# Graph GRU layer: one-hot edge counting in blocks of six destinations instead of five

### What does this kernel compute?

```python
h = relu(layernorm(x))
for _ in range(5):
    messages = h[dst] @ W_msg.T + b_msg
    agg = segment_sum(messages, src, 3125)
    gi = agg @ W_ih.T + b_ih;  gh = h @ W_hh.T + b_hh      # split into r, z, n
    r = sigmoid(i_r + h_r);  z = sigmoid(i_z + h_z);  n = tanh(i_n + r * h_n)
    h = (1 - z) * n + z * h
out = x + h
```

### What was edited?

Blocks have six `dst` in the same 256 edges: 521 blocks for 625. The first edge tile is compared for all six `dst` (150 columns), the second only for `dst` 2 to 5 of the block (100 columns; the last block keeps 150). Two batches of three blocks form a round with three comparisons: the low keys of both tiles (12 x 128 columns), the high keys of tile 0 (6 x 150), the high keys of tile 1 (6 x 100). Each of 87 rounds waits for the matmuls of the round two before it. The test of completeness moves from the key passes behind the second round and counts what the narrower one-hot can miss. Chunks have 126 rows (the last 101), so tiles of `src` are 504 columns wide (the last 101), and a chunk is seven whole batches; there is one ScalarE copy a batch. Loads and stores of `x`, `out` split off the last chunk.

```diff
-    KC = 125
-    NCH = N // KC
+    KC = 126
+    NCH = (N + KC - 1) // KC
+    ROWS = [min(KC, N - KC * k) for k in range(NCH)]
+    FULL = N // KC
...
-    BLK = 5
-    NB = N // BLK
+    BLK = 6
+    NB = (N + BLK - 1) // BLK
     HB = (N + P - 1) // P
     RS = HB * P
     SHIFT = 7
     CAP = 256
     NS = CAP // P
-    BG = 125
-    NG = NB // BG
+    BG = 105
+    NG = (NB + BG - 1) // BG
+    LOW1 = 2
     SEG = 256
     NSMP = E // SEG
     GRP = KC // BLK
-    BATCH = 4
+    BATCH = 3
     NBAT = (NB + BATCH - 1) // BATCH
-    BLOCKS = [range(BATCH * i, min(BATCH * i + BATCH, NB)) for i in range(NBAT)]
-    PIECES = [[(k, [b for b in blocks if b // GRP == k]) for k in sorted({b // GRP for b in blocks})]
-              for blocks in BLOCKS]
-    STAGED = [sum(len(p) for p in PIECES[:i + 1]) for i in range(NBAT)]
-    LASTBAT = [(GRP * k + GRP - 1) // BATCH for k in range(NCH)]
-    SLOTS = 3
+    PER = GRP // BATCH
+    COUNT = [min(BATCH, NB - BATCH * b) for b in range(NBAT)]
+    LASTBAT = [min(PER * (k + 1), NBAT) - 1 for k in range(NCH)]
+    NQ = (NBAT + 1) // 2
+    QCOUNT = [sum(COUNT[2 * q:2 * q + 2]) for q in range(NQ)]
+    SW = (BLK * HB, (BLK - LOW1) * HB)
+    AT_S0 = 2 * BATCH * NS * P
+    AT_S1 = AT_S0 + 2 * BATCH * SW[0]
+    SLOT = AT_S1 + 2 * BATCH * SW[1]
...
-    B0 = GRP * (NCH - LATE) // BATCH + 1
+    Q0 = 80
...
+        iota = adj[:, NCH * RS - SW[0]:NCH * RS]
+        held = adj[:, (NCH - 1) * RS:(NCH - 1) * RS + SLOT]
+        ahead = adj[:, (NCH - 2) * RS:(NCH - 2) * RS + SLOT]
+        slot = [held if q % 2 == 0 else ahead if q < Q0 else keys[:, 0:SLOT] for q in range(NQ)]
+        assert SLOT + SW[0] <= RS and 2 * RS <= NCH * 2 * H
...
-                nc.vector.tensor_scalar(seg_f[0:BG, g], cl_f[0:BG, g], float(BLK), None, ALU.is_lt, op1=ALU.add,
-                                        accum_out=nlow[0:BG, g:g + 1]).then_inc(dv, 1)
-                nc.vector.tensor_scalar(junk[0:BG, 0:CAP], cl_f[0:BG, g], 0.0, None, ALU.is_lt, op1=ALU.add,
-                                        accum_out=nhigh[0:BG, g:g + 1]).then_inc(dv, 1)
-                chain[0] += 2
-
...
-            def onehots(b):
-
-                if b >= B0 + 2:
-                    v.wait_ge(blocks_done, b - 1)
-                elif b >= SLOTS:
-                    v.wait_ge(blocks_done, b - SLOTS + 1)
-                n = len(BLOCKS[b]) * NS * 2
-                k4 = keys[:, b * OHN * 2:b * OHN * 2 + n * 2].rearrange("p (t o d) -> p t o d", o=1, d=2)
-                i4 = iota[:, :].rearrange("p (o j d) -> p o j d", o=1, d=2)
-                shape = [P, n, P // 2, 2]
-                nc.vector.tensor_tensor(slot[b][:, 0:n].rearrange("p t (j d) -> p t j d", d=2),
-                                        k4.broadcast_to(shape), i4.broadcast_to(shape), ALU.is_equal
-                                        ).then_inc(onehots_ready, 1)
+
+            def count_found():
+
+                nc.vector.tensor_scalar(seg_f[0:BG], cl_f[0:BG], float(BLK), None, ALU.is_lt, op1=ALU.add,
+                                        accum_out=nlow[0:BG, 0:1]).then_inc(dv, 1)
+                nc.vector.tensor_scalar(sk_f[0:BG, :, 0:P], cl_f[0:BG, :, 0:P], 0.0, None, ALU.is_lt, op1=ALU.add,
+                                        accum_out=nhigh[0:BG, 0:1]).then_inc(dv, 1)
+                nc.vector.tensor_scalar(sk_f[0:BG, 0:NG - 1, P:CAP], cl_f[0:BG, 0:NG - 1, P:CAP], float(LOW1), None,
+                                        ALU.is_lt, op1=ALU.add, accum_out=nhigh[0:BG, 1:2]).then_inc(dv, 1)
+                nc.vector.tensor_scalar(ndiff[0:BG, 0:1], blk_f[0:BG, NG - 1:NG], float(BLK * (NB - 1)), float(LOW1),
+                                        ALU.is_lt, op1=ALU.mult).then_inc(dv, 1)
+                chain[0] += 4
+                v.wait_ge(dv, chain[0])
+                link(nc.vector.tensor_scalar(sk_f[0:BG, NG - 1, P:CAP], cl_f[0:BG, NG - 1, P:CAP], ndiff[0:BG, 0:1], None,
+                                             ALU.is_lt, op1=ALU.add, accum_out=nhigh[0:BG, 2:3]))
+                link(nc.vector.tensor_reduce(ndiff[0:BG, 1:2], nhigh[0:BG, 0:3], AX.X, ALU.add))
+                nc.vector.tensor_tensor(nval[0:BG, 0:1], nlow[0:BG, 0:1], ndiff[0:BG, 1:2], ALU.subtract
+                                        ).then_inc(nval_ready, 1)
+
+            def compare(q, at, rows, width, key, low, last=False):
+
+                shape = [P, rows, width // 2, 2]
+                i4 = iota[:, low:low + width].rearrange("p (o j d) -> p o j d", o=1, d=2)
+                ins = nc.vector.tensor_tensor(
+                    slot[q][:, at:at + rows * width].rearrange("p (t j d) -> p t j d", t=rows, d=2),
+                    key.broadcast_to(shape), i4.broadcast_to(shape), ALU.is_equal)
+                if last:
+                    ins.then_inc(onehots_ready, 1)
+
+            def onehots(q):
+
+                if q >= 2:
+                    v.wait_ge(blocks_done, 2 * q - 2)
+                n, b0 = QCOUNT[q], 2 * BATCH * q
+                of = keys5[:, b0:b0 + n]
+                compare(q, 0, n * NS, P, of[:, :, :, 1:2, :].rearrange("p b s w d -> p (b s) w d"), 0)
+                compare(q, AT_S0, n, SW[0], of[:, :, 0, 0:1, :], 0)
+                if q < NQ - 1:
+                    compare(q, AT_S1, n, SW[1], of[:, :, 1, 0:1, :], LOW1 * HB, last=True)
+                else:
+                    compare(q, AT_S1, n - 1, SW[1], of[:, 0:n - 1, 1, 0:1, :], LOW1 * HB)
+                    compare(q, AT_S1 + (n - 1) * SW[1], 1, SW[0], of[:, n - 1:n, 1, 0:1, :], 0, last=True)
 
...
-            for b in range(NBAT):
-                onehots(b)
-                if b - 2 in HI_AFTER:
-                    j = HI_AFTER.index(b - 2)
-                    lo_part(j, j, init_bank[j], featT0)
-                if b == 2 * NT + 2:
+            for q in range(NQ):
+                onehots(q)
+                if q == 1:
+                    count_found()
+                if 2 <= q < NT + 2:
+                    lo_part(q - 2, q - 2, init_bank[q - 2], featT0)
+                if q == NT + 2:
...
-                for k, blocks in PIECES[b]:
-                    if k >= 2 and blocks[0] == GRP * k:
-                        act.wait_ge(adj_turned[k % 2], 16 * (k // 2))
-                    i, i0, n = blocks[0] - BATCH * b, blocks[0] - GRP * k, len(blocks)
-                    to = turn[k % 2].rearrange("p (h l) -> p h l", l=P)[:, :, BLK * i0:BLK * (i0 + n)]
-                    nc.scalar.activation(
-                        to.rearrange("p h (b c) -> p h b c", c=BLK),
-                        blkps[b % 2][:, i:i + n, 0:BLK * HB].rearrange("p b (c h) -> p h b c", h=HB), ACT.Copy
-                    ).then_inc(counts_staged, 1)
+                k, i = b // PER, b % PER
+                if k >= 2 and i == 0:
+                    act.wait_ge(adj_turned[k % 2], 16 * (k // 2))
+                n, at = COUNT[b], BLK * BATCH * i
+                to = turn[k % 2].rearrange("p (h l) -> p h l", l=P)[:, :, at:at + BLK * n]
+                nc.scalar.activation(
+                    to.rearrange("p h (b c) -> p h b c", c=BLK),
+                    blkps[b % 2][:, 0:n, :].rearrange("p b (c h) -> p h b c", h=HB), ACT.Copy
+                ).then_inc(counts_staged, 1)
 
...
-                pe.wait_ge(onehots_ready, b + 1)
+                q = b // 2
+                if b % 2 == 0:
+                    pe.wait_ge(onehots_ready, q + 1)
                 if b >= 2:
-                    pe.wait_ge(counts_staged, STAGED[b - 2])
-                for i in range(len(BLOCKS[b])):
-                    for t in range(NS):
-                        at = (i * NS + t) * 2
-                        last = nc.tensor.matmul(blkps[b % 2][:, i, 0:BLK * HB], slot[b][:, at + 1, :],
-                                                slot[b][:, at, 0:BLK * HB], start=(t == 0), stop=(t == NS - 1),
-                                                skip_group_check=True)
+                    pe.wait_ge(counts_staged, b - 1)
+                for i in range(COUNT[b]):
+                    r = BATCH * (b % 2) + i
+                    final = BATCH * b + i == NB - 1
+                    for t, (at, low) in enumerate(((AT_S0 + r * SW[0], 0),
+                                                   (AT_S1 + r * SW[1], 0 if final else LOW1 * HB))):
+                        last = nc.tensor.matmul(blkps[b % 2][:, i, low:SW[0]],
+                                                slot[q][:, (r * NS + t) * P:(r * NS + t + 1) * P],
+                                                slot[q][:, at:at + SW[0] - low],
+                                                start=(t == 0), stop=(t == NS - 1), skip_group_check=True)
...
-                k, i = (BATCH * b) // GRP - LAG, (BATCH * b) % GRP // BATCH
+                if b == 4:
+                    pe.wait_ge(nval_ready, 1)
+                    nc.tensor.matmul(psX[0:1, 0:1], nval[0:BG, 0:1], onecol[0:BG, 0:1], start=True, stop=True
```

(111 more changed lines are left out.)

29 lines of the change are left out of this document (12 added, 17 removed).

### What did one profiled run look like?

The page is one execution under the profiler, slowest core; times in us unless marked ns, Lnnn a source line. Parts: engine busy times, 40 slices in busy tenths (PEclk is TensorE's granted clock), DMA queues, the critical chain, the costliest instruction groups (busy, mean ns, idle before and its releaser), DMA issues.

```text
span 704.5 us, 8775 instructions
## 1 busy us (share of the span) xinstructions
PE 632.2 (90%) x3573; PEld 322.3 (46%) x3573; DVE 346.7 (49%) x524; ACT 218.6 (31%) x394; POOL 20.9 (3%) x35
## 2 busy tenths in 40 slices
PE   0157788989889999999999999999999999999993
PEld 0144444444444544544445444445444445444452
DVE  5689999999999256212224112225012225012234
ACT  0545555555555354111113111113011123012111
POOL 4420000000000000000000000000000000000000
PEclk9988999999999999999999999999999999999997
DMA  5216765657665402100003100003100003310001
GB/s 140 51 36 101 144 128 98 128 106 139 97 125 110 95 15 45 34 1 0 1 0 60 34 0 0 0 0 66 27 0 0 0 0 74 81 30 15 15 15 50
DMA packets 125297, 36.35 MB, mean 52 GB/s; under 512 B 116772, under 2 KB 124046, under 8 KB 125264
## 3 DMA queue, kind: packets, MB, share of 16 engines
q1 hardware_dynamic: 123344, 33.94, 24.8%
q0 software_dynamic: 1920, 1.94, 1.1%
HBM read 5.58 MB, written 1.60 MB: 10 GB/s over the span
## 4 chain that ended last, share of the span: by engine, by line
PE 67%; DVE 28%; DMA 2%; POOL 1%; issue 1%; ACT 1%; DVEq 0%; ACTq 0%
PE ps L931 37%; DVE adj L545 23%; PE ps L894 4%; PE ps L901 4%; PE ps L895 4%; PE ps L898 4%; PE ps L900 4%; PE ps L897 4%; PE ps L838 3%; DVE work L545 2%; POOL adj L381 1%; PE ps L854 1%; PE ps L811 1%; DVE adj L493 1%; DMA adj<-in_dst_dram,adj 1%
## 5 line engine op out<-in xcount | busy, mean ns | idle before, releaser
L931 PE MATMUL ps<-adj,msgs 125*128 125x500 f16 (+1 forms) x1400 | 269.9, 352 | 0.0
L931 PEld LDWEIGHTS ps<-adj,msgs 125*128 125x128 f16 x1400 | 128.7, 98 | 141.9 <-issue 12.7
L568 DVE SCALAR_TENSOR_TENSOR work<-ps,cols,work 128x500 f32<-128x500 f32 (+1 forms) x35 | 23.8, 681 | 288.1 <-ACT work L722 288.1
L545 DVE TENSOR_TENSOR adj<-work,adj 128x2048 f16<-128x2048 f16 x144 | 164.2, 1207 | 0.0
L706 ACT ACTIVATE msgs<-ps 128x500 f16<-128x500 f32 (+3 forms) x175 | 96.8, 564 | 84.6 <-PE ps L831 81.8
L831 PE MATMUL ps<-adj 128*128 128x125 f16 x1152 | 90.3, 223 | 23.1 <-DVE adj L545 11.9
L831 PEld LDWEIGHTS ps<-adj 128*128 128x128 f16 x1152 | 66.5, 99 | 87.5 <-DVE adj L545 83.9
L732 ACT ACTIVATE work<-ps,cols 128x500 f32<-128x500 f32 (+1 forms) x28 | 17.7, 633 | 285.8 <-PE ps L901 255.0
L854 PE MATMUL ps<-adj,msgs 125*128 125x500 f16 x288 | 83.4, 376 | 0.0
L574 DVE TENSOR_TENSOR work<-hT,work 128x500 f32<-128x500 f32 (+1 forms) x35 | 21.8, 624 | 28.7 <-ACT work L726 28.7
L838 PE MATMUL ps<-hT,WmT 128*128 128x500 f32 (+1 forms) x70 | 33.9, 566 | 0.0
(11 more groups left out here) (114 smaller groups left out, 357.1 us busy)
## 6 DMA issues: line engine op xcount, KB each, us to landing
msgs<-in_x_dram SPq DMA_DIRECT2D x1, 1562.5 KB
out_dram<-msgs SPq DMA_DIRECT2D x6, 250.0 KB
msgs<-msgs SPq DMA_TRANSPOSE x28, 3.2
adj<-msgs SPq DMA_TRANSPOSE x25, 5.7
adj<-in_L_gnn_W_ih_dram SPq DMA_DIRECT2D x1, 192.0 KB, 3.6
adj<-in_L_gnn_W_hh_dram SPq DMA_DIRECT2D x1, 192.0 KB, 4.7
adj<-in_dst_dram,adj POOLq DMA_INDIRECT x10, 3.9
msgs<-adj SPq DMA_TRANSPOSE x7, 3.3
```

The lines of the kernel that those rows point to most:

```text
L545: nc.vector.tensor_tensor(slot[b][:, 0:n].rearrange("p t (j d) -> p t j d", d=2), k4.broadcast_to(shape), i4.broadcast_to(shape), ALU.is_equal
L931: last = nc.tensor.matmul(bank[:, 0:w], msgs[0:KC, mpart(0, k, part):mpart(0, k, part) + H], adj[0:KC, k * RS + TW * j:k * RS + TW * j + w ...
```

### How long did it take before?

| | |
|---|---|
| time, median of 3 runs | 705.6 us (705.41 to 705.99) |
| profiled execution: its time, its span | 706.38 us, 704.5 us |
| TensorE busy | 632.2 us (90%) |
| VectorE busy | 346.7 us (49%) |
| ScalarE busy | 218.6 us (31%) |
| mean share of the DMA engines from 100 to 150 us | 0.61 |
| mean granted TensorE clock | 0.984 |
| chain that ended last | TensorE 67%, VectorE 28% (23% the comparisons, L545) |

### What was expected?

VectorE's comparisons were taken to set the pace from about 50 to 235 us. 21.9 us less there, with estimated costs of 1, 1, 1 and 0.5 us given back, made about -19 us: 687 us, between 682 and 692.

### What happened to the run time?

The kernel now needs 3.2% less time.

The changed kernel takes 683.1 us (median, 682.8 to 683.8) against 705.7 us of the kernel before in the same rounds: a ratio of 0.968, 95% interval 0.9667 to 0.9692, or 22.6 us less. The forecast was 687 us, between 682 and 692. The profiled execution took 682.8 us with a span of 681.0 us. The spans of the two profiled executions differ by 23.5 us, as the one before, at 706.38 us, lay above its median.

A forecast was written before the change was run, and what follows sets the result against it.

The forecast's parts named there:

- the pace of VectorE's comparisons: From about 50 to 235 us: VectorE's comparisons set the pace, 1.135 us each before, and TensorE waits for each.
- 21.9 us in all: Comparison path: 177.4 us before, 155.5 us after in 87 rounds of 1.79 us, so 21.9 us removed.
- The forecast's way to a slower time: Comparisons of 150 and 100 columns run at half rate: 68 us more, about 755 us; chance of slower 0.03.
- 1 us left as a net cost: Completeness test leaves the five key passes but returns as seven instructions between comparisons: net 1 us given back.
- TensorE's later first and last round: Counting stretch: TensorE gets its first and last round later, 1 us given back.
- the 504-column tiles of the steps: In the five steps: wider tiles of 504 columns give back 1 us.
- The half microsecond for the staging buffers: Transposition lands 5.7 us after issue, two staging buffers alternate: slack shrinks to about half a microsecond, 0.5 us added.
- TensorE would stay below VectorE: Per chunk in the counting: TensorE falls from about 6.4 to 5.8 us, closely below VectorE's 6.26 us.
- the slack beside VectorE is small: Per chunk: TensorE's 5.8 us lies closely below VectorE's 6.26; staging slack shrinks to about half a microsecond.

### Why the prediction held, and where its sum was off

**The main cause is the pace of VectorE's comparisons, and it was sized right.** While the edge counts were made, VectorE was busy almost without a gap before and after, and TensorE waited for it. A comparison costs 0.52 ns an element plus about 0.07 us. The change cuts the elements from 320,000 to 263,700 a run (29 us) and raises the comparisons from 157 to 262 (7 us back). The forecast was 1.79 us for a round of six blocks and 21.9 us in all; the profile after shows 67 rounds at 1.789 us, where 1.135 us for four blocks of five `dst` had been the pace. That it is VectorE and not the smaller work of TensorE or the DMA was shown by making only the comparison wider again, with TensorE's work unchanged: 694.5 us, 11.4 us more than the changed kernel's 683.1. The forecast's way to a slower time, narrow comparisons at half the rate, did not come: 300 elements more a round cost 0.154 us, 0.51 ns each.

The Trainium skill's page "VectorE: DVE Perf Modes", in the section on the TRN2 errata, gives such an instruction a fixed cost of 58 cycles at 0.96 GHz, 60 ns, beside half a cycle an element in the doubled 16-bit mode, and says that a single instruction lasts longer than this sum. The trace agrees with both: by that row 2,048 elements make 1.127 us, an estimate, and the comparisons of the kernel before start 1.135 us apart and last 1.206 us each. From their distances a comparison costs 0.52 ns an element and 68 to 70 ns an instruction in each of four kernels with differently cut comparisons.

**No single part of the change brings the gain.** Blocks of six in rounds of three blocks, with both edge tiles compared in full, took 701.1 us, and about 5 us of that gain is the earlier start of the comparisons; with the narrower second tile as well, which needs a third instruction, 699.0 us. Rounds of six blocks with the second tile in full (in 80 of 87 rounds, in three instructions) took 694.5 us. Only rounds of six with the narrow tile took 683.1 us. In small rounds the narrowing buys 2.1 us, since a saving of 150 elements (0.078 us) pays for another instruction (0.068 us); in large rounds it is worth twice that for the same instruction. Full-width rounds of six could also do with two instructions; from the measured costs that would be about 6 us below 694.5, an estimate that was not run.

**The step that was missing: the gathers.** The forecast had nothing for the group size, which falls from 125 to 105. With 125 put back alone the kernel took 686.0 us, 2.9 us more, and its first comparison started 3.9 us later. Each gather then took GpSimd 1.21 us for 0.97 and landed after 3.9 us for 2.7 (those of `dst`). VectorE waited 2.14 us for the first five and was 2.6 us later behind them, and so was ScalarE, whose layer norm needs VectorE's result; the other 1.3 us arise in the transpositions between there and the first comparison and were not traced further. In the changed kernel VectorE no longer waits for the first five gathers, so the chain before the first comparison leads through the load of `x` and the layer norm, and by this chain faster gathers alone would not bring it forward any more. With the costs below that did not come, the gathers cover the 4 us between 687 and 683.1; what is left over, about 1 us, is of the size of the differences from chip to chip.

By the Trainium skill's page "DMA: Bandwidth & Descriptors", section "Why a DMA increments its semaphore by 16 and not by 1", a transfer is spread over the largest number of engines up to 16 that divides its outer size on both sides. By that rule, as an estimate, 125 rows go over 5 engines and 105 over 15. The landings agree in direction (3.9 and 2.7 us); on how many engines a gather ran, no row here shows.

**The test of completeness: a small net cost, in part by luck.** The forecast took about 1 us off the start (three instructions of 0.34 us) and had 1 us left as a net cost. In the changed kernel the test takes 3.5 us between comparisons. Moved out of the key passes it let the first comparison of the kernel before start 2.4 us earlier; in the changed kernel 1.8 us are left for it of the 5.7 us, beside the 3.9 of the gathers. So the net is 1.1 to 1.7 us, an estimate: both the saving and the cost were larger than forecast, and the errors nearly cancel. Moved alone in the kernel before, the test cost 2.7 us (708.5 against 705.8 us), since VectorE then also waited 2.1 us for TensorE.

**Two costs that did not come.** A microsecond was charged for TensorE's later first and last round and another for the 504-column tiles of the steps. From the end of the last comparison to the end of the run the two profiles differ by 0.1 us, VectorE's waits before it by 0.2 us, and the steps' aggregation matmuls keep TensorE busy 270.0 us for 269.9, as the columns of the seven tiles are 3,125 in both. The half microsecond for the staging buffers is not seen either: ScalarE waited 2.7 us for transpositions before and after.

**The engines beside VectorE.** That TensorE would stay below VectorE was right: it was busy 43.69 of 50 us, 5.5 us of the 6.26 us that a chunk takes (5.8 were forecast). That the slack beside VectorE is small was right too. With the third comparison left out in most rounds (TensorE multiplies the old contents in its place) the kernel took 674.6 us, where VectorE's saving alone would have given 653: a chunk then took 5.8 us, of which TensorE was busy 5.2, and ScalarE waited 18.7 us in all for transpositions that still read its staging buffer. So of a further cut on VectorE only about 0.45 us a chunk would be seen. A third staging buffer was not tried; at best it would leave TensorE's 5.2 us, an estimate.

**What stays open.** Between 68 and 80 us VectorE waits 1.8 us for TensorE in the changed kernel, 1.6 of it just before 77.48 us. There TensorE's granted clock was low:

```profile
64.00:68.00 4.00, 1.55 (x23) 1.21 (x20) 4.00 (x8) 2.40 (x6) 0.00 (x0) 1.00 1.11 189
68.00:76.00 8.00, 5.94 (x45) 4.57 (x46) 7.88 (x16) 3.28 (x6) 0.00 (x0) 0.51 0.85 161
```

0.51 is about its 1.2 GHz level, after a stretch, 64 to 68 us, in which it was busy 1.55 of 4 us; in the kernel before the clock was 1.00 from 68 to 76 us and 0.64 from 76 to 80. A second cause stands beside the clock: TensorE waited 0.6 us, until 74.36 us, for the DMA transposition of the first messages, and had its first sums to make from there on, so that it was busy all of 76 to 80 us. Which of the two makes VectorE wait was not tested; together they are worth at most 1.8 us.

### What carries over to other kernels?

Where a stretch is one engine's instructions back to back, write its pace as elements times slope plus instructions times a fixed cost, both read from the trace, and apply it to the new cut: narrowing an operation that splits it in two pays only if each piece is long enough. Check what else a changed block size touches, here the row count of the gathers far ahead of the stretch. Before cutting the pacing engine further, compare the new period with the work of the next engine and with the landing time of each double-buffered transfer, its slowest landings too.

### What did the runs show of the hardware?

The size of an indirect gather matters beyond its bytes: 15 gathers of 125 rows of 1 KB made 1,920 packets and landed after 3.9 us (`dst`) and 4.2 us (`src`) in the kernel before, 15 of 105 rows made 720 packets and landed after 2.7 and 2.8 us, with a sixth fewer bytes. Back-to-back comparisons overlap: one of 2,048 elements lasts 1.206 us but the next starts 1.135 us after it. A staging buffer of 128 x 3,200 fp16 elements is held for the whole 5.6 to 7.4 us until its DMA transposition lands.
